# Two chosen experts per token instead of all nine: tokens sorted into 24 tiles of 128 rows, results added to the output by row number

## The edit

The routed experts are computed for the chosen tokens alone. After each batch's gate, VectorE and TensorE count the tokens of each expert so far (`rk`), and from each choice's position work out its place (one of up to nine tiles of an expert) and its slot (one of 128). One-hot matrices `EB` (expert and place, times the token's number or its weight) and `RB` (slot) are multiplied (`ls`), which puts number and weight of a token into the slot's column; the four batches are added up in `acc`. `tot` makes from the counts the table of 24 tiles, each with its expert, and `pick` selects the 24 columns. The list needs the counts of all four batches before it is complete.

The normalised tokens are stored in DRAM by token (`token_rows`). The shared expert runs per batch inside the table of times (`sa`, `sb`, `sd`), and its result with the residual is stored to the output. Then, for each of the 24 tiles, GpSimd gathers 128 rows by number, TensorE turns them, multiplies with the weights of the expert that the table names (read with an address from a register), VectorE and ScalarE gate them, TensorE turns the result and multiplies down, and GpSimd adds 128 rows by number to the output in DRAM. An add is issued when the one before it has landed. Empty slots go to 128 spare rows. All nine experts' weights are split before the first tile. The output is now token by feature.

The diff, cut to its core:

```diff
-                           ("wo1", ("st", 3, b)), ("ln3", ("ln", 3, b)), ("xt3", ("xt", 3, b)), ("xt3", ("xx", b)),
-                           ("gl", ("gl", b)), ("gate", ("gate", b)), ("cwT", ("cwT", b))):
+                           ("wo1", ("st", 3, b)), ("ln3", ("ln", 3, b)), ("xt3", ("xt", 3, b)),
+                           ("gl", ("gl", b)), ("gate", ("gate", b)), ("cwT", ("cwT", b)), ("rk", ("rk", b)),
+                           ("eb", ("eb", b)), ("ls", ("ls", b))):
             yield at + AT[name], step
+        at = AT[f"SH{b}"]
+        yield at, ("sa", b)
+        yield at + 0.1, ("sb", b)
+        yield at + AT["sd"], ("sd", b)
+    yield AT["tot"], ("tot",)
+    yield AT["pick"], ("pick",)
+    yield AT["fill"], ("fill",)
     for p in range(2, 6):
         yield AT[f"W{p}"], ("split", p)
-    for e in range(4):
+    for e in range(NE + 1):
         yield AT[f"E{e}"], ("split", 6 + e)
...
-    for b in range(B):
-        for e in range(NE + 1):
-            yield ("expert", b, e)
-            if b == 0 and e + 4 <= NE:
-                yield ("split", 10 + e)
...
+            elif kind == "fill":
+                sp.dma_start(xrows[B * TP:N_OUT], zeros[0:SLOTS]).then_inc(s_clear, 16)
+            elif kind == "split":
+                if loaded < N_PIECES:
+                    load_piece(loaded)
+                    loaded += 1
+            elif kind == "ln" and step[1] == 3:
+                b = step[2]
+                sp.wait_ge(xn_ok, LN_NO[step] + 1)
+                sp.dma_start(xrows[TP * b:TP * b + TP].rearrange("(t p) d -> p t d", p=TC), xn[:, b % 2]).then_inc(s_row3[b % 2], 16)
+                if b == B - 1:
+                    sp.wait_ge(s_row3[0], 32)
+                    sp.wait_ge(v_full, V_NO["xt", 3, 2] + 1)
+                    sp.dma_start(bf[:, :], biases).then_inc(s_bias, 16)
+            elif kind == "sd":
+                b = step[1]
+                sp.wait_ge(v_free, FREE_NO[step] + 1)
+                sp.dma_start(out[TP * b:TP * b + TP].rearrange("(t p) d -> p t d", p=TC), X[:, b]).then_inc(s_base[b], 16)
         for b in range(B):
-            sp.wait_ge(acc_free, b + 1)
-            sp.dma_start(out[b].rearrange("(c p) t -> p c t", p=128), outb[:, b % 2]).then_inc(s_out[b % 2], 16)
-        for n in range(2):
-            sp.wait_ge(s_out[n], 16 * (B // 2))
+            sp.wait_ge(s_base[b], 16)
+        sp.wait_ge(s_add, 16 * TILES)
...
-            elif kind == "expert":
-                _, b, e = step
-                n = (NE + 1) * b + e
-
-                def down(b, e):
-
-                    n = (NE + 1) * b + e
-                    wh, wl = We[e]
-                    if e == 0:
-                        if b:
-                            pe.wait_ge(acc_free, b)
-                        for m in range(2):
-                            bias_h, bias_l = w("eb", 0, m)
-                            pe.matmul(ACC[:, m, 0:TP], bias_h, cwx[:, b, :], start=True, stop=False)
-                            pe.matmul(ACC[:, m, 0:TP], bias_l, cwx[:, b, :], start=False, stop=False)
-                    pe.wait_ge(h_ok, n + 1)
-                    for m in range(2):
-                        for c in range(2):
-                            a = 4 * D + D * c + 128 * m
-                            ins = exact(ACC[:, m, 0:TP], wh[:, a:a + 128], wl[:, a:a + 128],
-                                        ehh[:, n % 2, c], ehl[:, n % 2, c], False, e == NE and c == 1)
-                    ins.then_inc(down_done, 1)
-
-                wh, wl = We[e]
-                if n == 0:
-                    pe.wait_ge(v_free, len(V_NO))
-                    pe.wait_ge(a_free, len(A_NO))
-                if b == 0:
-                    pe.wait_ge(w_lo, len(PIECES) + e + 1)
-                for up, full, free, at in ((UP_A, ma_full, ma_free, 0), (UP_B, mb_full, mb_free, D)):
-                    if n:
-                        pe.wait_ge(free, n)
-                    for m in range(2):
-                        for c in range(2):
-                            a = 2 * D * c + at + 128 * m
-                            ins = exact(up[:, m, 0:TP], wh[:, a:a + 128], wl[:, a:a + 128],
-                                        XMh[:, b, c], XMl[:, b, c], c == 0, c == 1)
-                    ins.then_inc(full, 1)
-                if e:
-                    nc_ = NE * b + e - 1
-                    if nc_:
-                        pe.wait_ge(mc_free, nc_)
-                    a = W_COLS["sel"][0] - W_COLS["eb"][0] + 128 * (e - 1)
-                    pe.matmul(CWB[:, 0, 0:TP], Ebh[:, a:a + 128], cwx[:, b, :], start=True, stop=True).then_inc(mc_full, 1)
-                if n:
-                    down((n - 1) // (NE + 1), (n - 1) % (NE + 1))
-                if n == B * (NE + 1) - 1:
-                    down(b, e)
...
+            elif kind == "rk":
+                b = step[1]
+                pe.wait_ge(mk_ok, b + 1)
+                u = unit(step)
+                ones = cc("ones")[0:TC, 0:TC]
+                pe.matmul(u[0:TC, 0, 0:NC * NE], cc("tri")[0:TC, :], mk[:, b].rearrange("p t e -> p (t e)"),
+                          start=True, stop=False)
+                pe.matmul(u[0:TC, 0, NE:NC * NE], ones, mk[:, b, 0:2].rearrange("p t e -> p (t e)"), start=False, stop=False)
+                ins = pe.matmul(u[0:TC, 0, 2 * NE:NC * NE], ones, mk[:, b, 0], start=False, stop=b == 0)
+                if b:
+                    for t in range(NC):
+                        ins = pe.matmul(u[0:TC, 0, NE * t:NE * t + NE], ones, run[:, b], start=False, stop=t == NC - 1)
+                ins.then_inc(v_full, 1)
+            elif kind == "ls":
+                b = step[1]
+                pe.wait_ge(eb_ok, b + 1)
+                u = unit(step)
+                for x in range(2):
+                    for n in range(2 * NC):
+                        ins = pe.matmul(u[0:KINDS, 0, SLOTS * x:SLOTS * x + SLOTS], EB[:, x, n, :], RB[:, n, :],
+                                        start=n == 0, stop=n == 2 * NC - 1)
+                ins.then_inc(v_full, 1)
+            elif kind == "pick":
+                pe.wait_ge(v_free, FREE_NO["ls", B - 1] + 1)
+                pe.wait_ge(tab_ok, 1)
+                u = unit(step)
+                for x in range(2):
+                    ins = pe.matmul(u[:, 0, TILES * x:TILES * x + TILES], acc[:, x, :], sel[:, :], start=True, stop=True)
+                ins.then_inc(v_full, 1)
+            elif kind == "tot":
+                pe.wait_ge(run_ok, B)
+                u = unit(step)
+                pe.matmul(u[0:128, 0, 0:NE], cc("ones")[0:TC, :], run[:, B], start=True, stop=True).then_inc(v_full, 1)
+            elif kind in ("sa", "sb"):
+                b = step[1]
+                if step == ("sa", 0):
+                    pe.wait_ge(w_lo, len(PIECES) + 1)
+                pe.wait_ge(v_free, FREE_NO["xt", 3, b] + 1)
+                u = unit(step)
+                up(u, 0 if kind == "sa" else D, *We[0], XMh[:, b % 3], XMl[:, b % 3], TP).then_inc(
+                    a_full if kind == "sa" else v_full, 1)
+            elif kind == "sd":
+                b = step[1]
+                pe.wait_ge(v_free, FREE_NO["cwT", b] + 1)
+                pe.wait_ge(h_ok, b + 1)
+                u = unit(step)
+                wh, wl = We[0]
+                bias_h, bias_l = w("eb", 0)
+                for t in range(NC):
+                    dst = flat(u)[0:TC, D * t:D * t + D]
+                    pe.matmul(dst, cwx[:, b, tok(t)], bias_h, start=True, stop=False)
+                    pe.matmul(dst, cwx[:, b, tok(t)], bias_l, start=False, stop=False)
+                    for c in range(2):
+                        a = 4 * D + D * c
+                        ins = exact(dst, ehh[:, b % 2, c, tok(t)], ehl[:, b % 2, c, tok(t)], wh[:, a:a + D], wl[:, a:a + D],
+                                    False, c == 1)
+                ins.then_inc(v_full, 1)
+
+        def turn_rows(t):
+
+            pe.wait_ge(s_xs[t % 3], 16 * (t // 3 + 1))
+            if t >= 2:
+                pe.wait_ge(tx_lo, t - 1)
+            for c in range(2):
+                ins = pe.transpose(TX[:, t % 2, 128 * c:128 * c + 128], xs[:, t % 3, 128 * c:128 * c + 128], cc("ident"))
+            ins.then_inc(tx_full, 1)
+
+        def weights_of(at, a, n):
+
+            return [Wall[:, part * EXPERT + a:][:, bass.ds(at, n)] for part in range(2)]
+
+        def up_rows(t, at):
+
+            pe.wait_ge(one_ok, t + 1)
+            if t >= 2:
+                pe.wait_ge(g_ok, t - 1)
+            dst = UP[:, t % 2, :]
+            pe.matmul(dst, one[:, t % 2, :], bh[:, :], start=True, stop=False)
+            pe.wait_ge(tx_hi, t + 1)
+            for c in range(2):
+                wh, wl = weights_of(at, 2 * D * c, 2 * D)
+                pe.matmul(dst, xsh[:, t % 2, c], wh, start=False, stop=False)
+                pe.matmul(dst, xsh[:, t % 2, c], wl, start=False, stop=False)
+            pe.wait_ge(tx_lo, t + 1)
+            for c in range(2):
```

(282 more changed lines are left out.)

208 lines of the change are left out of this document (125 added, 83 removed), and 3 rows, old and new, of the table AT.

## What the kernel has to compute

```
h   = layernorm(x)
p   = softmax(h @ gate_w + gate_b)          # 8 routed experts
top = two largest of p
y   = swiglu(h @ sw1 + sb1) @ sw2 + sb2     # shared expert
for e in top:
    y += p[e] * (swiglu(h @ rw1[e] + rb1[e]) @ rw2[e] + rb2[e])
out = x + y
```

## The kernel as it stood

| what | value |
| --- | --- |
| median time of 3 runs | 581.34 us |
| the profiled execution's own time | 580.13 us |
| its span in the trace | 578.3 us |
| TensorE busy | 465.0 us (80%) |
| VectorE busy | 334.8 us (58%) |
| ScalarE busy | 231.0 us (40%) |
| GpSimd busy | 138.9 us (24%) |
| mean granted TensorE clock | 0.838 |

### Profiler output for the unedited kernel

One profiled execution on the slowest core, in us unless ns is written; L12 is line 12 of the kernel. 1 busy time (PEld: TensorE's weight loads), 2 busy tenths in 40 slices (PEclk: granted clock), 3 DMA queues, 4 the chain that ended last, 5 costly groups with the idle time before them and its releaser, 6 DMA issues.

```text
span 578.3 us, 8469 instructions
## 1 busy us (share of the span) xinstructions
PE 465.0 (80%) x3252; PEld 387.8 (67%) x3252; DVE 334.8 (58%) x669; ACT 231.0 (40%) x453; POOL 138.9 (24%) x221
## 2 busy tenths in 40 slices
PE   4376488888988989687499998353899999999996
PEld 3255365465555547365499877342889999999996
DVE  5732756646565573635443645756596566556664
ACT  0322246564364464665467665331441111121111
POOL 9721502122125211312420341311570000000000
PEclk9767579788598568686799988665999999999999
DMA  8336312241231410000100011101130000000000
GB/s 223 95 101 121 91 39 82 50 93 39 58 58 45 97 55 2 1 0 2 34 22 2 1 59 52 52 4 54 56 110 1 19 2 1 18 1 2 20 1 19
DMA packets 11101, 25.78 MB, mean 45 GB/s; under 512 B 1338, under 2 KB 8026, under 8 KB 10282
## 3 DMA queue, kind: packets, MB, share of 16 engines
q1 hardware_dynamic: 11060, 25.23, 16.9%
HBM read 19.73 MB, written 5.28 MB: 43 GB/s over the span
## 4 chain that ended last, share of the span: by engine, by line
PE 43%; DVE 14%; ACT 4%; issue 3%; POOL 0%; DVEq 0%; ACTq 0%
PE unit L536 13%; PE unit L538 12%; PE unit L537 12%; DVE st L1129 2%; DVE ehh L1137 1%; PE unit L739 1%; PE unit L563 1%; ACT xn L870 1%; DVE xm L1254 1%; DVE ehl L1138 1%; DVE X L1242 1%; DVE gq L1349 1%; DVE gt L1351 1%; DVE X L1288 1%; DVE sig L1285 1%
## 5 line engine op out<-in xcount | busy, mean ns | idle before, releaser
L1211 DVE TENSOR_REDUCE mx<-unit 86x2 f32<-86x514 f32 x96 | 63.7, 686 | 34.6 <-PE unit L632 34.0
L1027 ACT ACTIVATE es<-unit,cst 128x258 f32<-128x258 f32 x72 | 30.3, 473 | 121.2 <-PE unit L538 121.1
L536 PE MATMUL unit<-XMh,We 128*128 128x258 f32 x256 | 72.5, 283 | 0.7 <-ACT es L1027 0.7
L537 PE MATMUL unit<-XMl,We 128*128 128x258 f32 x256 | 72.2, 282 | 0.0
L538 PE MATMUL unit<-XMh,We 128*128 128x258 f32 x256 | 72.1, 282 | 0.0
L955 ACT ACTIVATE P<-unit 86x516 f32<-86x516 f32 x96 | 55.0, 588 | 31.1 <-PE unit L649 31.0
L632 PE MATMUL unit<-Kst,Qst 128*86 128x258 f32 x192 | 53.6, 379 | 12.3 <-DVE mx L1211 4.9
L649 PE MATMUL unit<-Qst,Kst 128*86 128x258 f32 x192 | 51.1, 359 | 12.6 <-DVE mx L1211 8.7
L632 PEld LDWEIGHTS unit<-Kst,Qst 128*86 128x86 f32 x192 | 30.0, 200 | 40.3 <-ACT P L955 14.6
L1370 DVE SCALAR_TENSOR_TENSOR eg<-unit,cst,es 128x258 f32<-128x258 f32 x64 | 28.1, 481 | 47.8 <-PE unit L538 47.4
L536 PEld LDWEIGHTS unit<-XMh,We 128*128 128x128 f32 x256 | 48.2, 188 | 0.9 <-issue 0.9
(11 more groups left out here) (237 smaller groups left out, 1174.3 us busy)
## 6 DMA issues: line engine op xcount, KB each, us to landing
stage<-experts SPq DMA_DIRECT2D x9, 768.0 KB, 4.2
qk_scratch<-qh SPq DMA_DIRECT2D x8, 258.0 KB, 2.7
qk_scratch<-ql SPq DMA_DIRECT2D x8, 258.0 KB, 2.7
Qst<-qk_scratch SPq DMA_DIRECT2D x8, 258.0 KB
Kst<-qk_scratch SPq DMA_DIRECT2D x8, 258.0 KB
stage<-weights SPq DMA_DIRECT2D x3, 512.0 KB, 3.6
xps<-patches SPq DMA_DIRECT2D x4, 338.6 KB, 9.8
Qst<-qk_scratch SPq DMA_DIRECT2D x8, 129.0 KB
```

Of the source, the lines that this page charges most:

```text
L536: pe.matmul(dst, lh, rh, start=first, stop=False)
L537: pe.matmul(dst, lh, rl, start=False, stop=False)
L1027: ins = act.activation(es[:, n % 2, m], UP_A[:, m, 0:TP], ACT.Silu, bias=cst[:, a:a + 1])
L1211: dve.tensor_reduce(mx[:, i % 2, n // 4, a:a + 2], u[0:TC, :, 0:T], AX, ALU.max).then_inc(v_free, 1)
```

## Measured

Slower: a run takes 2.6% more time than it did.

The changed kernel takes 598.71 us (median of 4 runs, 594.93 to 600.33) against 583.08 us for the kernel before, measured beside it: a ratio of 1.0264 (95% interval 1.0207 to 1.0321). It is slower by 2.6%. The forecast was 544 us with a range of 500 to 592 us, so it had the direction wrong.

The account below looks back on a forecast made before the run. TensorE's dense experts were taken to bound the kernel after the last gate. With the change, list ready at 434 us, 12 us pipeline filling and 96 us of adds end at 542 us, 544 us as measured; range 500 to 592 us.

Parts of the forecast that it names:

- list of tokens: After the last gate, built on VectorE beside shared-expert work and stalls: fetching of tokens starts at 434 us.
- 12 us to fill the pipeline: Between list and steady tiles: gather, turn, up, turn, down take about 12 us, first result at 446 us.
- 24 adds at 4 us each: At the kernel's end: adds go one at a time, exceed TensorE's 2.6 us and set the pace, 96 us.
- the dense experts bound the last 170 us on TensorE: After the last gate, 404.39 to 574.43 us: TensorE busy throughout at full clock with the dense experts.
- the saving of some 85 us: TensorE after the last gate: only each token's two chosen experts remain, so it could save some 85 us.
- its terms, 170 - 17 - 63: TensorE after the last gate: dense experts 170 us, less shared expert 17 us and 24 sorted tiles 63 us.
- 2.6 us per tile: TensorE on one sorted tile: about 20 products of 258 columns plus four transposes, 2.6 us.
- the list's small operations (14 us): VectorE after the last gate: about 35 small linked operations at about 0.4 us, 14 us.
- the shared experts' operations on VectorE (13 us): Shared experts' VectorE work in the same queue as the list of tokens: up to 13 us.
- the stalls: VectorE while the list is built: a few stalls of 3.6 us beside GpSimd's weight splits.
- The way to the other side: Adds at the end: 6.5 us each with issue, 156 us, end about 604 us; slower by over 2%: chance 0.18.

## Afterwards

### Why the prediction was wrong

The main cause of the loss is the chain of 24 adds, of which each waits until the one before has landed. They went 4.75 us apart and took 115 us from the first issue to the end; without that wait they went 3.1 us apart. With three arrays to add to in turn, two of them cleared early, so that only the wait between adds differed (and the last sum of the three was left out), the kernel took 562.12 us instead of 598.71 us, and against the kernel before it was 3.65% faster instead of 2.64% slower. The wait for the add before thus costs 37 us, more than twice the loss of 15.6 us. Of the forecast's own miss of 55 us the adds make only 19 us, since it had most of their time in its sum; its largest miss is the list of tokens, which was ready 27 us later than forecast.

A second cost of about the size of the whole loss is GpSimd's splitting of the last five experts' weights (the subtraction that makes a weight's low half), which has to be done before the first tile and falls into the making of the list. While GpSimd subtracts 128x1536 for 3.4 us, some VectorE operations beside it last until it is done: a cast of 128x516 took 3.21 us that takes 0.43 us otherwise. With the subtraction cut to one column the kernel took 582.35 us, 16.4 us less. With the three arrays and the cut subtraction together it took 547.12 us. The gains add up, so the two are separate. The Trainium skill, page "GPSIMD Engine Reference", section "1. Specifications", says that GpSimd shares its SBUF interfaces with VectorE and contends with operations that have two SBUF inputs or run in a mode that uses two ports. The trace agrees in part: of the five long operations two had two SBUF inputs, and three were casts, with one input each, of which no trace shows whether they use two ports. An addition with one of its inputs in PSUM took its usual 0.95 us beside GpSimd (at 442.97 us).

The forecast's sum was: list of tokens ready at 434 us, 12 us to fill the pipeline, 24 adds at 4 us each, so an end at 542 us of the span and 544 us as measured. Point by point, in its order:

- That the dense experts bound the last 170 us on TensorE, and that the change would cut this work, was right. TensorE's busy time fell from 465.0 to 434.4 us in all, and from 450 to 500 us it was busy for 36 of 50 us instead of 50. The size was not: of the saving of some 85 us (its terms, 170 - 17 - 63, make 90) the busy time from 404 us to the end shows 37 us, 164.2 against 127.4 us, at granted clocks of 0.59 to 0.87 instead of 0.99. The forecast's 2.6 us per tile came out near 3.2 us at full clock where nothing held TensorE up (tile results `Y` at 481.57 and 484.73 us). Neither number enters the sum, in which the slower adds set the pace.
- The list was put at 434 us and was ready at 461.2 us: 27 us of the miss. I had priced the list's small operations (14 us) and the shared experts' operations on VectorE (13 us) and named the stalls, but added them up as work of one engine. The small operations came out at about 15 us (433.2 to 437.6, 449.4 to 458.8 and 459.7 to 461.4 us). What failed is the overlap: list and shared experts stand in the queues of three engines in front of one another. The gate of the last batch was scored at 419.8 us, and VectorE took up its weights at 433.2 us, behind the third batch's shared expert, for whose products it had waited 4.0 us and whose cast then stalled. With the shared experts of three batches moved behind the list the numbers were ready 18.8 us sooner, at 442.4 us, and with GpSimd's subtraction cut at 449.4 us. The two share the stalled casts and were not run together, so how far they add up is open. The move alone won no time (599.58 us): the same work then stood between list and tiles.
- Filling the pipeline was put at 12 us and took 21 us. The first gather landed after 6.1 us (the median of all is 2.8 us; the store of the last batch's shared expert, issued at 459.8 us, was under way beside it, but the cause wasn't tested). TensorE, idle for most of the 14 us before (3.6 us busy), ran the first tiles at a granted clock of 0.57, so mostly at the lower of its levels, 1.2 of 2.4 GHz. It does the products up of three tiles before the first product down. How the 9 us divide among these was not measured.
- One add at a time was rightly seen to set the pace, but sized at 4 us from a plain store of 258 KB that landed in 2.9 us. It took 4.75 us: 3.8 us to landing, for 1.58 us of which GpSimd is busy with the issue, and 0.75 us until the next issue starts; that is 4.55 us, near the median distance of 4.58 us, and single longer ones make up the rest. The last adds, with no gather left, came 4.4 to 4.6 us apart; the longest distances, 5.0 to 6.0 us, all had a gather beside them, but many others with a gather took 4.4 to 4.7 us, so that the gather is the cause isn't shown. That is 19 us from the first add to the end, 115 against 96 us.
- 27, 9 and 19 us are 55 us, and 598.7 is 54.7 us above 544. The step that failed is the sum of what follows the last gate: all three terms were estimates, all were too low, and together they ate the 37 us (581.34 to 544) that the forecast had left of the gain on TensorE. That the adds would set the pace was right, and that term was only too small; the list's term was wrong in kind, since it left out the waits between engines. The way to the other side was named as adds of 6.5 us each. It came at 4.75 us, with the list late as well.

That the kernel with three arrays and the cut subtraction came out at 547 us, near the forecast, is no support for the forecast's terms. It leaves out the last sum of the three arrays and has other low halves of five experts' weights, and its terms are others: a pace of 3.1 us where the forecast had 4, and a list ready at 448.6 us where the forecast had 434.

### What to carry to other kernels

Before work is cut on a busy engine, write down the chain that will set the end afterwards, and price each link as a round trip: issue, landing, and the time until the waiter starts (here 4.55 of the 4.75 us), not the transfer alone. A chain of 24 dependent round trips to DRAM doesn't get shorter with the products; ask first whether the adds can go to separate arrays or be spread so that several are under way. The price of summing those arrays at the end was not measured here. And work that was hidden under a busy engine (here the splitting of five experts' weights) comes into the open when that engine's work is taken away.

### What the runs showed of the hardware

A store of 258 KB from 86 partitions in rows of 1 KB ran at 46 to 48 GB/s and used 0.13 to 0.14 of the DMA engines' time, which held up the tiles where more of it was asked: with the shared expert's result stored three times per batch GpSimd waited 16.7 us for the stores, and 60 us where they also came late. The Trainium skill, page "DMA: Bandwidth & Descriptors", section "Why a DMA increments its semaphore by 16 and not by 1", says that a DMA runs on the largest number of engines up to 16 that divides the slowest dimension of both its sides. For 86 that works out to 2; the share of about 2/16 agrees.

An indirect add of 128 rows of 1 KB holds GpSimd for 1.58 us and a gather for 0.99 us, with 0.3 us between issues, which makes 3.2 us per tile. TensorE's results came every 3.18 us where it was busy throughout at full clock, so the 3.1 us between adds that no longer wait for each other is not GpSimd's limit alone.

In the changed kernel four of the five VectorE operations that stalled beside GpSimd's subtractions ended 0.1 to 0.3 us after one of these did (beside the fifth ran two subtractions that the trace lists as one): the cast from 429.31 us at 432.52 us with GpSimd done at 432.24 us, the cast from 445.33 us at 448.78 us with GpSimd done at 448.48 us.
